# An LSTM over 512 steps: a scale for each row of x, GpSimd out of the loop, four chunk buffers, Wx ahead of Wh

## The diff under test

x gets a scale per row: the maximum of each row is taken on VectorE, for four blocks in the setup and for one later block in each turn of the loop. ScalarE scales 128 columns of rows at a time, TensorE transposes them in fp32, ScalarE keeps the high part and VectorE the low one. Only four blocks of x are loaded ahead of Wh; the other twelve of the ring follow it and the bias. GpSimd does nothing after the constants. VectorE evacuates a chunk, scales it by the row's unit and adds the bias in one operation, into one of four `staged` buffers, each with its own semaphore of landed rows. Six chunks instead of eight precede the loop. Wx gets its scale and is split before Wh's maximum is known. The loops of ScalarE and VectorE have bodies of 16 steps instead of 4; TensorE's keeps 4.

```diff
-    FIRST = CHUNK_BLOCKS * QUADS
+    FIRST = QUADS + 2
...
-            for to, first, done in ((x_late, XRING, s_x_late), (x_rows, 0, s_x_first)):
...
+            for blk in range(SCALED):
+                load_x(blk, s_x_first)
             for k in range(K):
                 sp.dma_start(wh_raw[:, k, :], wh[k * P:(k + 1) * P, :]).then_inc(s_wh_in[k], 16)
+            sp.dma_start(b_raw[:, :], b.unsqueeze(0).broadcast_to([P, GATES * H])).then_inc(s_bias_in, 16)
+            for blk in range(SCALED, XRING):
+                load_x(blk, s_x_rest)
...
-                sp.wait_ge(s_biased, chunk + 1)
+                sp.wait_ge(s_evac, chunk + 1)
...
-                        sp.dma_start(seeds[row:row + N, ds(slot, ST), :], biased[:, q * C * HALF:(q + 1) * C * HALF]
-                                     ).then_inc(s_seed_in, 16)
+                        sp.dma_start(seeds[row:row + N, ds(slot, ST), :], staged[j][:, q * C * HALF:(q + 1) * C * HALF]
+                                     ).then_inc(s_seed_in[j], 16)
...
-            def split_x(blk):
...
-            def add_bias(chunk, j):
-                pool.wait_ge(s_evac, chunk + 1)
-                if not isinstance(chunk, int) or chunk:
-
-                    pool.wait_ge(s_seed_in, chunk * LANDED)
-                nc.gpsimd.tensor_tensor(biased, staged, bias_rows[:, j * COLS:(j + 1) * COLS], ALU.add).then_inc(s_biased, 1)
...
-                for part, bank in enumerate((p_xt, p_xt_low)):
-                    t = nc.tensor.matmul(bank[:, 0:P], x_parts[:, part, ds(at, P)], ident16[:, :], start=True, stop=True)
-                t.then_inc(s_xt_psum, 1)
+            def transpose_x_piece():
+                nc.tensor.transpose(p_xt[:, 0:P], x_scaled[:, :], ident[:, :]).then_inc(s_xt_psum, 1)
...
+                        if u == UNROLL - 1 and parts & (NEXT if group == GROUPS - 1 else XT):
...
+                                scale_x(x_scaled[:, :], rows_at + (group + 1) * P, scale_new[:, 0:1], 1)
...
+                nc.vector.tensor_tensor(flat_lo[:, ds(at, P)], p_xt[:, 0:P], flat_hi[:, ds(at, P)], ALU.subtract
+                                        ).then_inc(s_xt, 1)
...
+            def evacuate(chunk, j, blk, bank, by):
+
+                dve.wait_ge(s_proj_psum, chunk + 1)
+                if not isinstance(blk, int) or blk:
+
+                    dve.wait_ge(s_seed_in[j], blk * LANDED)
+                nc.vector.scalar_tensor_tensor(staged[j][:, :], bank[:, :], by, bias_rows[:, j * COLS:(j + 1) * COLS],
+                                               ALU.mult, ALU.add).then_inc(s_evac, 1)
...
+                        if (group, u) == (2, 2) and parts & NEXT:
...
+                            most_of(most_now[:, :], x_rows[:, ds((blk + SCALED) % XRING, 1), :].rearrange("p s d -> p (s d)"), AX.X
+                                    ).then_inc(s_x_most, 1)
...
+                        if (group, u) == (3, 2) and parts & NEXT:
...
+                            clamp(most_now[:, :]).then_inc(s_x_clamped, 1)
...
+                            exponent(power_new[:, :], most_now[:, :]).then_inc(s_x_power, 1)
...
+                            inverse(scale_new[:, :], power_new[:, :]).then_inc(s_x_scale, 1)
+                        if u == UNROLL - 1 and projects(parts, group):
+
+                            dve.wait_ge(s_unit, blk + (1 + group // 2))
+                            evacuate(blk * GROUPS + (FIRST + group), (FIRST + group) % QUADS, chunk_block(blk, group), p_proj,
+                                     unit_now[:, 0:1])
```

More of the change, by code:

```diff
@@ L23 @@
 from concourse import mybir
+import itertools
 from contextlib import ExitStack
@@ L69, in lstm_residual_kernel @@
     BIAS = 127
-    WH, WX, X, H0 = range(4)
+    WH, WX, H0 = range(3)
     def by_gate(w):
@@ L105, in lstm_residual_kernel @@
         x_rows = sb("x_rows", [P, XRING, D], fp32)
-        x_scaled = sb("x_scaled", [P, D], fp32)
-        b_raw = sb("b_raw", [P, GATES * H], fp32)
-        staged, biased = b_raw[:, 0:COLS], b_raw[:, COLS:2 * COLS]
+        x_scaled = sb("x_scaled", [P, P], fp32)
+        shared = sb("b_raw_then_rows", [P, GATES * H], fp32)
+        b_raw = shared
+        h_hist = shared[:, 0:2 * D].bitcast(fp16).rearrange("p (k s b t) -> p k s b t", k=HRING * K, s=2, b=N)
+        out_rows = shared[:, 2 * D:4 * D].rearrange("p (s d) -> p s d", s=2)
+        staged = [sb(f"staged{j}", [P, COLS], fp32) for j in range(QUADS)]
         bias_rows = sb("bias_rows", [P, GATES * H], fp32)
-        x_parts = sb("x_parts", [P, 2, D], fp16)
         xt_hi = sb("xt_hi", [P, K, XT_RING * P], fp16)
         xt_lo = sb("xt_lo", [P, K, XT_RING * P], fp16)
-        h_hist = sb("h_hist", [P, HRING * K, 2, N, ST], fp16)
         h_now = [sb(f"h_now{i}", [P, K, N], fp32) for i in range(2)]
-        out_rows = sb("out_rows", [P, 2, D], fp32)
         h_win = [sb(f"h_win{i}", [P, K, WINDOW], fp16) for i in range(2)]
@@ L132, in lstm_residual_kernel @@
         most = sb("most", [P, 4], fp32)
-        most_parts = sb("most_parts", [P, 2 * LOADS + 2 * K], fp32)
+        most_parts = sb("most_parts", [P, 2 * K], fp32)
+        x_most = sb("x_most", [P, SCALED], fp32)
+        x_power = sb("x_power", [P, SCALED], fp32)
+        x_scale = sb("x_scale", [P, SCALED], fp32)
+        x_unit = sb("x_unit", [P, 2], fp32)
+        unit_now = sb("unit_now", [P, 1], fp32)
+        most_now = sb("most_now", [P, 1], fp32)
+        power_new = sb("power_new", [P, 1], fp32)
+        power_held = sb("power_held", [P, 1], fp32)
+        scale_new = sb("scale_new", [P, 1], fp32)
         top = sb("top", [4, 1], fp32)
@@ L166, in seeds_at @@
             return seeds[:, ds(step % RING, 1), :].rearrange("p t c -> p (t c)")
-        XT_BANKS = [bank[:, 0:K * P] for bank in (p_xt, p_spare, *rec)]
+        XT_BANKS = [bank[:, 0:K * P] for bank in (p_xt, p_spare, rec[0])]
         PROJ_BANKS = (p_proj, p_out, p_xt, p_spare)
@@ L173, in lstm_residual_kernel @@
         s_small_in = sem("small_in")
-        s_x_late = [sem(f"x_late{c}") for c in range(LOADS)]
-        s_x_first = [sem(f"x_first{c}") for c in range(LOADS)]
+        s_x_first = sem("x_first")
+        s_x_rest = sem("x_rest")
         s_x_in = sem("x_in")
@@ L191, in lstm_residual_kernel @@
         s_x_scaled = sem("x_scaled")
-        s_x_high = sem("x_high_part")
-        s_x_parts = sem("x_parts_ready")
+        s_x_most = sem("x_most")
+        s_x_clamped = sem("x_clamped")
+        s_x_power = sem("x_power")
+        s_x_held = sem("x_power_held")
+        s_x_scale = sem("x_scale_ready")
+        s_unit = sem("unit_now")
         s_xt_psum = sem("xt_psum")
@@ L200, in lstm_residual_kernel @@
         s_bias_rows = sem("bias_rows_ready")
-        s_biased = sem("projection_biased")
-        s_seed_in = sem("seed_rows_landed")
+        s_seed_in = [sem(f"seed_rows_landed{j}") for j in range(QUADS)]
         s_bank_set = sem("bank_bits_set")
@@ L217, in lstm_residual_kernel, with projects, chunk_block @@
         s_stored = sem("stored")
[L221 to L225, removed]
+        PROJ, HALF_PROJ, XT, NEXT, LATE, OUT = 1, 2, 4, 8, 16, 32
+        late = XRING - SCALED
+        last_next, last_xt = BLOCKS - SCALED, BLOCKS - AHEAD
+        BLOCK_SEGMENTS = [(0, 1, PROJ | XT | NEXT), (1, late, PROJ | XT | NEXT | OUT), (late, last_next, PROJ | XT | NEXT | LATE | OUT),
+                          (last_next, last_xt, PROJ | XT | OUT), (last_xt, BLOCKS - 2, PROJ | OUT),
+                          (BLOCKS - 2, BLOCKS - 1, HALF_PROJ | OUT), (BLOCKS - 1, BLOCKS, OUT)]
+        TURN_SEGMENTS = [(0, GROUPS, PROJ | XT), (GROUPS, last_xt * GROUPS, PROJ | XT | OUT),
+                         (last_xt * GROUPS, CHUNKS - FIRST, PROJ | OUT), (CHUNKS - FIRST, CHUNKS, OUT)]
+        def projects(parts, group):
+            return parts & PROJ or (parts & HALF_PROJ and group < 2)
+        def chunk_block(blk, group):
+            return blk + (FIRST + group) // QUADS
         block = ctx.enter_context(nc.Block())
@@ L257, in store @@
                              out_rows[:, ds(blk % 2, 1), :].rearrange("p s d -> p (s d)")).then_inc(s_stored, 16)
-            sp.wait_ge(s_wx_split, K)
             for chunk in range(FIRST + QUADS):
                 place_seeds(chunk, chunk % QUADS, chunk // QUADS * ST)
-            for first, end in ((1, XRING + 1), (XRING + 1, BLOCKS - CHUNK_BLOCKS)):
+            for first, end in ((1, XRING + 1), (XRING + 1, BLOCKS - 2)):
                 with sp.Fori(first, end) as blk:
-                    slot = sp.snap(((blk + CHUNK_BLOCKS) % (RING // ST)) * ST)
-                    for j in range(QUADS):
-                        if j == QUADS - 1:
+                    slots = [sp.snap(((blk + i) % RING_BLOCKS) * ST) for i in (1, 2)]
+                    for group in range(GROUPS):
+                        if group == GROUPS - 1:
                             store(blk - 1)
@@ L272, in _ @@
```

(193 more changed lines are left out.)

124 lines of the change are left out of this document (40 added, 84 removed).

## The program it belongs to

```
# x: (8, 512, 512) = (batch N, steps T, features D); h0: (8, 512); Wx, Wh: (512, 2048); b: (2048,); all float32
xW = einsum('ntd,dg->ntg', x, Wx) + b
def step((h, c), xw_t):
    a = xw_t + h @ Wh
    i, f, o = sigmoid(a[:, :512]), sigmoid(a[:, 512:1024]), sigmoid(a[:, 1024:1536])
    g = tanh(a[:, 1536:])
    c = f * c + i * g
    h = o * tanh(c)
    return (h, c), h
out = x + hs        # hs: h of all 512 steps; c starts at 0
```

## Baseline

| what | before |
|---|---|
| busy: TensorE, VectorE, ScalarE, GpSimd | 1455.4, 1352.0, 981.6, 277.0 us |
| chain that ended last | TensorE 44%, VectorE 32%, ScalarE 8%, issue 7%, DMA 4% |
| GpSimd, one bias addition (L314) | x128, mean 1302 ns |
| GpSimd, three passes over a block of x (L293, L300, L303) | x28, mean 1039, 1046, 1193 ns |
| VectorE, split of h (L756) | x1024, mean 199 ns |
| ScalarE, evacuation of a chunk (L509) | mean 688 ns |

### Its profile

How to read it: one execution, slowest core, us unless ns; L and a number is a source line. 1 busy time by engine, 2 the same in 40 slices (tenths; PEclk the granted TensorE clock), 3 DMA queues, 4 the chain that set the end, 5 groups by cost and what they waited for, 6 DMA issues and landing times.

```text
span 2173.3 us, 159811 instructions
## 1 busy us (share of the span) xinstructions
PE 1455.4 (67%) x67707; PEld 1121.0 (52%) x67707; DVE 1352.0 (62%) x7465; ACT 981.6 (45%) x3842; POOL 277.0 (13%) x227
## 2 busy tenths in 40 slices
PE   0142777777777777777777777777777777777754
PEld 0011555555555555555555555555555555555554
DVE  4621666666666666666666666666666666666665
ACT  0201445444545455444444454544444454444444
POOL 0311111011111110111111110111111111100000
PEclk9575999999999999999999999999999999999999
DMA  5433232323233323323232323232332323233200
GB/s 204 124 38 41 30 40 42 45 41 45 41 45 43 41 38 42 46 41 46 41 48 40 39 41 40 39 38 39 39 40 37 39 34 43 36 43 41 38 5 10
DMA packets 81850, 97.91 MB, mean 45 GB/s; under 512 B 4889, under 2 KB 70425, under 8 KB 80673
## 3 DMA queue, kind: packets, MB, share of 16 engines
q1 hardware_dynamic: 81824, 97.55, 30.1%
HBM read 22.04 MB, written 8.39 MB: 14 GB/s over the span
## 4 chain that ended last, share of the span: by engine, by line
PE 44%; DVE 32%; ACT 8%; issue 7%; DMA 4%; SPq 3%; POOL 1%; ACTq 0%; POOLq 0%; DVEq 0%
PE rec L379 44%; DVE summed L719 8%; ACT gates L542 8%; DVE turned L712 8%; DVE products L727 6%; DVE h_win L756 4%; DMA seeds<-b_raw 3%; SPq L239 2%; DVE h_win L749 2%; DVE gates L735 2%; DVE h_now L750 2%; DMA seeds<-in_L_cond_Wh_dram 1%; POOL b_raw L314 1%; SPq L250 1%; DVE wx_lo L603 0%
## 5 line engine op out<-in xcount | busy, mean ns | idle before, releaser
L379 PE MATMUL rec<-wh_parts,h_win 128*32 128x128 f16 x65536 | 1025.8, 221 | 585.5 <-DVE h_win L756 542.8
L379 PEld LDWEIGHTS rec<-wh_parts,h_win 128*32 128x32 f16 x65536 | 949.6, 98 | 733.7 <-ACT rec L512 649.1
L712 DVE STREAM_TRANSPOSE turned<-rec 128x128 f32<-128x128 f32 x1024 | 323.3, 316 | 439.5 <-PE rec L379 404.1
L542 ACT ACTIVATE gates<-summed 128x64 f32<-128x64 f32 x1024 | 262.4, 256 | 490.0 <-DVE summed L719 477.0
L556 ACT ACTIVATE h_hist<-h_win 128x64 f16 x512 | 249.1, 487 | 343.6 <-DVE h_win L756 312.2
L314 POOL TENSOR_TENSOR b_raw<-b_raw,bias_rows 128x512 f32<-128x512 f32 x128 | 166.7, 1302 | 1675.4 <-ACT b_raw L509 1597.0
L727 DVE SCALAR_TENSOR_TENSOR products<-gates 128x48 f32<-128x48 f32 x1024 | 234.6, 229 | 132.8 <-ACT gates L542 121.3
L548 ACT ACTIVATE tanh_c<-gates 128x16 f32<-128x16 f32 x1024 | 211.9, 207 | 146.0 <-DVE gates L735 146.0
L512 ACT ACTIVATE rec<-seeds 128x128 f32 (+1 forms) x1026 | 273.6, 267 | 0.0
L719 DVE TENSOR_TENSOR summed<-turned 128x64 f32<-128x64 f32 x1024 | 252.9, 247 | 17.6 <-DVE turned L712 0.2
L749 DVE TENSOR_TENSOR h_win<-products,tanh_c 128x16 f16<-128x16 f32 x1024 | 175.2, 171 | 76.9 <-ACT tanh_c L548 76.9
(11 more groups left out here) (105 smaller groups left out, 458.1 us busy)
## 6 DMA issues: line engine op xcount, KB each, us to landing
seeds<-b_raw SPq DMA_DIRECT2D x512, 128.0 KB
x_rows<-in_x_dram SPq DMA_DIRECT2D x32, 256.0 KB
out_dram<-out_rows SPq DMA_DIRECT2D x32, 256.0 KB
seeds<-in_L_cond_Wx_dram SPq DMA_DIRECT2D x4, 1024.0 KB, 7.9
wh_parts<-in_x_dram SPq DMA_DIRECT2D x16, 256.0 KB
seeds<-in_L_cond_Wh_dram SPq DMA_DIRECT2D x4, 1024.0 KB, 23.5
b_raw<-in_L_cond_b_dram SPq DMA_DIRECT2D x1, 1024.0 KB, 19.9
h_rows<-in_cond_dram SPq DMA_DIRECT2D x1, 16.0 KB
```

Of the source, the lines that this page charges most:

```text
L379: m = nc.tensor.matmul(to[j * ROWS:(j + 1) * ROWS, :].rearrange("p (g f) -> p g f", g=GATES), window(win, k, q), by_gate(w)[:, k, :, q * C ...
L542: nc.scalar.activation(gates[cut][:, 0:GATES * GC], summed[cut][:, :], ACT.Tanh, scale=unit_reg).then_inc(s_gates, 1)
L712: nc.vector.transpose(turned[u % 2][:, cut * GATES:(cut + 1) * GATES, :], rec[cut][:, 0:HALF].rearrange("p (g f) -> p g f", g=GATES)).then ...
```

## A guess before measuring

The prediction took the setup ahead of step 0 and the chain of each of the 512 steps as the bounds: 86 + 1883 + 11 for the end = 1980 us, 1988 us with the leftover, range 1962 to 2035.

## Measured

The edit saved 5.6% of the run time.

The changed kernel takes 2058.40 us, the median of 4 runs (2051.58 to 2061.55), against 2186.22 us before (4 runs): a ratio of 0.9436, 95% interval 0.9371 to 0.95. It is faster by 128 us. The profiled execution of after has a span of 2059.7 us, that of before 2173.3 us.

A forecast was written before the change was run, and what follows sets the result against it.

The forecast's parts named there:

- GpSimd beside VectorE: Loop: GpSimd's work slows VectorE; without it 511 steps at 3.684 us take 1883 us, 86 us less.
- VectorE's added work: Loop: evacuation every fourth step, about 0.74 us, and per-block small operations mostly hide in idle time; 5 to 10 us lost.
- the 3.684 us of the last steps of before: Loop: time of each of the last eight steps, with GpSimd idle, against 3.853 us; applied to 511 steps.
- The setup: Ahead of step 0: Wh lands about 40 us earlier, last scaled weights at about 60 us, step 0 near 86 us, 107 us earlier.
- its last term: End of setup: some 18 us of remaining x loads precede the seed rows; four chunks land at about 83 us.
- four staged buffers let the landings of the seed rows overlap: Setup: with four staged buffers instead of one, chunk landings of about 9 us each overlap; all four land at about 83 us.
- the sum of 1980 us before the leftover: Whole kernel: 86 us to step 0, 1883 us of loop and 11 us for the end.
- the leftover: Whole kernel: an allowance the prediction does not itemize, taking its sum from 1980 to 1988 us.

## Review

### Why the prediction was right about the gain and wrong about its size

The main cause of the outcome, 2058.40 us against 2186.22, is in two gains and one loss. Step 0 starts 93.0 us earlier (99.97 instead of 192.97 us), and with GpSimd out of the way a block takes 58.6 us instead of 61.3 to 61.6. But 15 pauses of VectorE, where one of its 16-step loops jumps back, take 57.8 us away again: with blocks 1 to 27 in one loop that stands elsewhere in the program, the same work took 2000.58 us.

**GpSimd beside VectorE: right, and its size in part by luck.** The prediction said that GpSimd holds up the steps and that without it the loop loses 86 us. The kernel before with GpSimd's passes in the loop cut from 512 to 8 columns, all instructions and waits kept, lost 87.7 us in its loop, and its VectorE additions went from a mean of 247 to 223 ns. That 86 and 87.7 lie so close is luck in part: 511 steps at 3.684 us are 17 us more than at the 3.65 us of this run (58.40 us for 16 steps), while its first step took 15.80 us, 12 us more than the others, and gives most of that back. With the passes put back beside the kernel after, which then took 2248.13 us, an addition of 0.23 us on VectorE took 0.81 us and ended with GpSimd's pass. The Trainium skill's page "SBUF — State Buffer", in its section "Who interferes with whom", states that VectorE's second pair of ports is shared with GpSimd and held by one of them for a whole instruction. By that rule a VectorE instruction that needs the pair waits until the other engine's pass is over; the 0.81 us agree.

**VectorE's added work: right.** Expected were 5 to 10 us lost in all to the evacuation of the chunks, which VectorE takes over, and to the small operations beside it. With one loop a block of after takes 58.66 us, and the kernel before with short GpSimd passes 58.40: 0.26 us a block, 8 us over 31 blocks. The evacuation of 0.75 us hides in VectorE's idle time.

**The loops of 16 steps: the step that was missing.** The prediction multiplied 511 steps by the 3.684 us of the last steps of before and gave the longer bodies no cost. VectorE's body for blocks 12 to 27 paused about 3 us at each of its 15 jumps back, while that for blocks 1 to 11 never did. Neither the late rows of x nor the one instruction more is the reason: with one loop the same late blocks took 58.66 us each, with both bodies made equal the second still paused 15 times (2059.93 us), and with 64 memsets put ahead of all loops the pauses moved to blocks 1 to 11 and left blocks 12 to 27 (2041.57 us). So the place of the body in the program decides. In each pause code is brought again: the instruction queue moved 79 packets in blocks 12 to 27 and 7 in the 689 us ahead of them, and 23 in the whole run with one loop; where the memsets had moved the pauses, it moved 56 in blocks 1 to 11 and 4 in blocks 12 to 27.

The Trainium skill's page "Runtime: NRT & Kernel Launch", in its section "Instruction fetch mechanics", describes for the engines other than TensorE a store of two blocks of 256 instructions, and a stall for fetching when a taken branch's target is in neither. By that rule, as an estimate, a body pauses when it lies in three such blocks, numbered from 0 by the instructions of VectorE's program: 708 to 1034 (blocks 2, 3 and 4) and 444 to 769 (1, 2 and 3) do, and paused; 380 to 705 (1 and 2) and 772 to 1098 (3 and 4) don't, and didn't. All four bodies agree, but the second reaches its third block by two instructions, and the count is good to about three: the rule fits, and is not shown. The packets in the trace are of about 8 KB (0.65 MB in 79), where the page gives blocks of 16 KB. Blocks of half the size, 128 instructions, would not sort the bodies by their number: 380 to 705, 708 to 1034 and 444 to 769 each lie in four, and only the last two paused.

A pause costs more than its 3 us where TensorE's clock falls behind it. Windows of after, a step's matmuls behind a pause, then those of a later step; the last three figures are the granted clock, the transfer share and GB/s:

```profile
1009.10:1012.75 3.65, 3.61 (x129) 3.44 (x130) 1.27 (x6) 1.23 (x5) 0.00 (x0) 0.50 0.54 61
1014.40:1016.50 2.10, 2.07 (x129) 1.94 (x130) 1.33 (x7) 0.60 (x3) 0.00 (x0) 1.00 0.00 0
```

After 3.84 us without a matmul the clock granted here is 0.50 of full speed, 1.2 GHz, and the 128 matmuls take 3.60 us; at full speed they take 1.97 us. Not every pause had it: behind 6 of the 15 the 128 matmuls took 1.97 us, behind the others 2.53 to 3.60 us.

**The setup: the direction right, its last term too small.** Expected was step 0 near 86 us; it came at 99.97 us. That the last weights come 40 us earlier held (the last maximum over Wh ends at 44.1 us, not 84.4 us). Wrong was the step that four staged buffers let the landings of the seed rows overlap, and that the remaining loads of x stand in front of them. The DMA rates of after, 0 to 100 us, 2.5 us a slice:

```profile
GB/s 52 377 429 426 420 239 214 212 218 358 419 397 216 213 167 173 173 203 203 203 147 2 0 0 65 57 58 57 59 66 61 58 58 58 58 57 58 57 61 61
```

The loads of x are over at 52 us, and the queue then stands idle until the first chunk is evacuated at 60 us. From there four chunks of 512 KB land at a steady 57 to 66 GB/s until 98.3 us, about 9 us a chunk, as one alone took before (8.6 to 9.4 us). They were bound by the rate of these transfers and not by a latency that overlaps; whether that rate comes of the 8 partitions that each of them writes was not tried. So the 93.0 us of the setup come, within a microsecond, of three gains: the last maximum over Wh 40 us earlier; 18 us less from its end to the first transfer of seed rows (59.8 less 44.1 us, instead of 117.75 less 84.4); and four chunks without gaps ahead of step 0, in 38.5 us, instead of six turns of 12.36 us, 74 us.

**The first steps: not in the sum.** The prediction counted every step at 3.684 us. Steps 0 to 15 took 72.0 us, 13 us more than 16 of those. Most of it is TensorE standing still for 8.85 us in step 1, with nothing that the profile shows to wait for. In that time one packet came on q8, another queue that brings instructions (0.29 MB in 18 packets over the run). That TensorE waits for the code of its loop there is likely and was not tried. The kernel before had a first step of 15.79 us for another reason, whose cost is part of the 86 us that the prediction put down to GpSimd: TensorE waited for GpSimd's split of x, which itself came behind the landing of a chunk of seed rows. The run with GpSimd's passes cut to 8 columns kept these first passes whole, and the wait with them. The timelines, of the kernel before and of that run:

```profile
208.41 0.29 PE L353 MATMUL p_xt<-ident,x_parts 128*128 128x128 f16 x1 [11.09 <-POOL x_parts L303]
...
200.29 0.28 PE L353 MATMUL p_xt<-ident,x_parts 128*128 128x128 f16 x1 [10.45 <-POOL x_parts L303]
```

Put together, against the sum of 1980 us before the leftover, in the profiled execution: 14 us for step 0, 13 us for the first block, 52 us for blocks 12 to 27 (62.2 us instead of 58.9, 16 times), 4 us for the last blocks, and 4 us less for blocks 1 to 11, give 2059 us; the span is 2059.7 us.

### What to carry to other kernels

Take one step's or block's time for each segment of a loop, not a mean over the span: two copies of one body with different times point to the program and not to the data. When a body on an engine is unrolled further, look in the trace for idle time put down to "issue" at the jump back and for packets on the instruction queues; whether a body pauses can hang on where it stands, so fewer copies or a shift of some instructions is worth a run. And ask of a wait for transfers whether it is latency or rate: more buffers take away gaps, not bytes.

### What the hardware showed that was not expected

- A shift of 64 instructions moved the pauses from one VectorE loop to the other: 10 pauses in blocks 1 to 11 (62.2 us a block) and none in blocks 12 to 27 (58.6 us), where it had been none and 15.
- ScalarE's body was unrolled too, and no idle time of it is put down to "issue" in the waits of after.
- Chunks of seed rows moved at 57 to 66 GB/s with four under way and at 56 to 61 GB/s one at a time (512 KB in 8.6 to 9.4 us), while the loads of whole rows ahead of them moved at 147 to 429 GB/s.
- The same GpSimd addition of 1.3 us costs a step 0.2 us when it begins in VectorE's idle time (before) and 0.6 to 1.0 us when it begins just ahead of the next step (put back beside after).
